# A fused attention and ternary feed-forward kernel: stage kinds shifted per engine by a table, signs on ScalarE, Q units and sums on VectorE, a new order

## The chip, the cores and the metric

The kernel runs on one core of one Trainium2 chip. The metric is the device time of one launch in microseconds (us). Before the change three runs gave 828.2, 834.01 and 834.49, median 834.01. A separate profiled execution took 835.23, of which the span from the first to the last instruction is 833.1.

## What is computed

For x of 4 batches by 512 tokens by 512 features the result is `x + attention(layernorm(x)) + ffn(x)`, in float32. Cut to what matters:

```python
def ternary_quant(w):
    scale = jnp.mean(jnp.abs(w)) + EPS
    q = jnp.clip(jnp.round(w / scale), -1.0, 1.0) * scale
    return w + jax.lax.stop_gradient(q - w)
# attention: q = x@wq (16 heads of 32), k = x@wk, v = x@wv (8 heads), RoPE on q and k,
# scores = q.k / sqrt(32), softmax, out = probs @ v, then out @ wo
up = jnp.einsum('bsd,ed->bse', x, wu)        # 2048 hidden features
gate = jnp.einsum('bsd,ed->bse', x, wg)
hidden = jax.nn.silu(up) * gate
ffn = jnp.einsum('bse,de->bsd', hidden, wd)
out = x + attention(xn) + ffn(xn)            # xn is the layernorm of x
```

All four blocks of keys are kept and the maximum of the two masks is zero everywhere, so the softmax runs over all 512 keys.

A ternary quarter is thus "the weight above theta, below minus theta, or between", with theta half the mean absolute value of the whole matrix.

## The kernel before, in words

The program is written engine by engine, each engine a list of stages in a fixed order, with semaphores between them. The stages are named by tuples. `x`, `xs`, `ln` are the layernorm and the transposed split of x (float16 high and low part). `kv` and `q` are projections of 128 tokens, 12 matmuls each; the 8 heads of such a unit are rotated, split (`khi`, `qhi`) and transposed (`kt`, `qt`). `m` is one head's row maximum for 128 tokens, one matmul and one reduction of 512 columns on VectorE (line 844), 64 per batch; `mrow` collects them. `sum` is the absolute sum of one quarter of a feed-forward matrix (three matrices w = 0, 1, 2 for up, gate and down; four quarters k each), and `th` makes the threshold theta of matrix w out of four sums. `tern` turns a quarter into fp8 signs. `up` and `gate` are a chunk's products, `d` the down product, `at` and `w` the output projection of the attention.

The list `BEFORE` is the startup: all of it must be past on an engine before that engine starts the main loop. The loop has 64 slots, one per batch and head (16 heads a batch). A slot has two halves of scores (line 1077, written `L1077`), two exponentials for each half on ScalarE (lines 663 and 666), a subtraction on VectorE for the low part (line 912, `lo_part`), the values product of the slot before (lines 1120 and 1123), and one feed-forward chunk: up product, tanh, a product on VectorE (918), gate product, one more product on VectorE (925), and two operations on GpSimd (498 and 501). Beside that fixed skeleton the tables `BESIDE` (repeated for each batch) and `FIRST` (batch 0 alone) place the other stages at one of seven positions of a slot. Every engine reads the same tables, so a stage stands at the same place in each engine's queue.

Three slots named in `EXTRA` take a second feed-forward chunk. Ternary quarters go over the weights twice on VectorE: `x < -theta` (786), then `(x > theta) - that` (790). The absolute sums are all on ScalarE (648). Q units are rotated on GpSimd (462, 467, 468) after ScalarE has copied them out of PSUM (613); the four K units of batch 0 are rotated on VectorE (800, 807, 808). The three projection weights share one stage `wqkv` (739, 746 to 754, 557, 759). Banks of PSUM are handed to stages in turn, in the order of the tables.

The last stages, `LAST`, come after the last slot's values product: the transposes of the last four heads, and four output products of 12 matmuls each (1034), each with an addition on VectorE (879) and a store.

## Time and profile before

| what | value |
|---|---|
| profiled execution | 835.23 us |
| its span | 833.1 us |
| PE, DVE, ACT, POOL busy | 716.0, 570.9, 498.6, 497.7 us |
| mean granted clock of TensorE | 0.945 of full |
| first scores of the main loop | 86.7 us |
| last values product starts | 811.26 us |

PE is TensorE's matmuls, DVE is VectorE, ACT is ScalarE, POOL is GpSimd, SP is the queue that issues the transfers. The page gives busy time by engine over the whole span. Since the program has a startup, a ramp with batch 0's one-time work, a steady part and an end, shares by stretch tell more: each stretch has its own engine that is full. A clock of 0.5 in a stretch is the 1.2 GHz level of TensorE, 1.0 the 2.4 GHz level; between them, part of the stretch was at either.

### The profile page before, as it was taken

How to read it: one execution, taken by the hardware profiler on the slowest of the kernel's cores; microseconds unless marked ns; L12 is line 12 of the kernel's file. 1: busy time of each engine (PE TensorE's matmuls, PEld its weight loads, DVE VectorE, ACT ScalarE, POOL GpSimd, SP SyncE). 2: the span in 40 equal slices, each digit the busy share in tenths (PEclk: the TensorE clock that was granted, in tenths of full speed). 3: DMA queues.
4: the chain of work that ended last, by engine and by line, in shares of the span. 5: the costliest groups of instructions: out<-in, count | busy, mean ns of one | idle time of the engine just before them, and what ended most of it. 6: DMA issues, size and time to landing. Idle time of an engine off the chain costs nothing.

```text
span 833.1 us, 14393 instructions
## 1 busy us (share of the span) xinstructions
PE 716.0 (86%) x5550; PEld 381.7 (46%) x5550; DVE 570.9 (69%) x838; ACT 498.6 (60%) x626; POOL 497.7 (60%) x638
## 2 busy tenths in 40 slices
PE   1865768869699898988989999999989999999966
PEld 1441334424454454544555455544555455544432
DVE  5548779977469955875358956895459857876651
ACT  3676535546565656535777566646867477447760
POOL 3150686458984568544896568556986578435720
PEclk9965969989989999999999999999999999999997
DMA  9910101003201010002100000001000000000001
GB/s 324 387 54 1 51 1 51 1 3 106 95 1 52 1 52 2 14 26 65 51 1 2 2 2 2 13 26 65 2 1 2 0 3 1 27 26 2 2 1 50
DMA packets 18467, 32.67 MB, mean 39 GB/s; under 512 B 2400, under 2 KB 3552, under 8 KB 18400
## 3 DMA queue, kind: packets, MB, share of 16 engines
q1 hardware_dynamic: 18400, 31.76, 11.0%
q8 instruction: 44, 0.72, 0.4%
q14 instruction: 23, 0.19, 0.1%
HBM read 27.43 MB, written 4.19 MB: 38 GB/s over the span
## 4 chain that ended last, share of the span: by engine, by line
PE 35%; POOL 17%; DVE 6%; issue 6%; ACT 1%; POOLq 0%; DVEq 0%; ACTq 0%
PE psum L1085 12%; PE psum L1046 7%; PE psum L1034 5%; PE psum L1077 3%; PE psum L1013 3%; POOL hid L498 3%; POOL rope_b L462 2%; POOL rope_a L462 2%; PE psum L1120 2%; POOL hid L501 2%; PE psum L966 2%; POOL tk L473 2%; DVE pp L912 1%; POOL r L468 1%; PE psum L1123 1%
## 5 line engine op out<-in xcount | busy, mean ns | idle before, releaser
L663 ACT ACTIVATE p<-psum,few 128x1024 f32<-128x1024 f32 x128 | 142.9, 1117 | 96.4 <-PE psum L1077 91.4
L844 DVE TENSOR_REDUCE mx<-psum 128x1 f32<-128x512 f32 x256 | 167.3, 682 | 42.5 <-PE psum L1013 42.4
L912 DVE TENSOR_TENSOR pp<-p,pp 128x1024 f16<-128x1024 f32 x128 | 166.4, 1300 | 36.8 <-ACT pp L666 36.8
L666 ACT ACTIVATE pp<-psum,few 128x1024 f16<-128x1024 f32 x128 | 142.1, 1110 | 0.0
L1085 PE MATMUL psum<-xn_t,t_up 128*128 128x512 f16 x512 | 134.0, 388 | 0.0
L498 POOL TENSOR_TENSOR hid<-h,few 128x512 f16<-128x512 f32 x64 | 99.2, 1549 | 54.4 <-DVE h L925 54.1
L1085 PE MATMUL psum<-xn_t,t_gate 128*128 128x512 f16 x512 | 131.4, 385 | 0.0
L1046 PE MATMUL psum<-t_down,hid 128*128 128x512 fp8e4 x512 | 123.8, 386 | 8.0 <-DVE mx L844 5.8
L486 POOL TENSOR_TENSOR norm_s<-osb 128x128 f32<-128x128 f32 x64 | 33.2, 519 | 145.7 <-DVE rden L930 145.6
L976 PE MATMUL psum<-w_qkv,xn_t 128*128 128x256 f16 (+1 forms) x576 | 100.1, 329 | 8.6 <-DVE mx L844 4.8
L1013 PE MATMUL psum<-kst,stq 96*128 96x512 f16 x256 | 89.8, 398 | 14.7 <-DVE mx L844 6.2
L1077 PE MATMUL psum<-stq,kst 98*128 98x512 f16 x256 | 77.6, 384 | 5.2 <-ACT pp L666 5.0
L501 POOL TENSOR_TENSOR hid<-h,hid 128x512 f16<-128x512 f32 x64 | 78.4, 1225 | 5.0
L1046 PEld LDWEIGHTS psum<-t_down,hid 128*128 128x128 f16 x512 | 49.3, 99 | 66.9 <-issue 10.2
L976 PEld LDWEIGHTS psum<-w_qkv,xn_t 128*128 128x128 f16 x576 | 58.6, 103 | 44.7 <-issue 15.9
L1085 PEld LDWEIGHTS psum<-xn_t,t_gate 128*128 128x128 fp8e4 x512 | 50.4, 99 | 62.1 <-issue 5.3
L1085 PEld LDWEIGHTS psum<-xn_t,t_up 128*128 128x128 fp8e4 x512 | 50.1, 99 | 62.0 <-issue 5.7
L871 DVE SCALAR_TENSOR_TENSOR y<-psum,few,y 128x512 f32<-128x512 f32 x64 | 47.8, 747 | 33.2 <-PE psum L1046 33.2
L925 DVE SCALAR_TENSOR_TENSOR h<-th,psum 128x512 f32<-128x512 f32 x64 | 43.9, 686 | 36.8 <-issue 20.6
L1120 PE MATMUL psum<-va,pp 128*128 128x65 f16 x1024 | 62.3, 195 | 6.0 <-DVE pp L912 5.9
L1120 PEld LDWEIGHTS psum<-va,pp 128*128 128x128 f16 x1024 | 51.4, 98 | 18.4 <-DVE pp L912 8.1
L1123 PE MATMUL psum<-va,pp 128*128 128x33 f16 x1024 | 59.9, 179 | 0.0
(125 smaller groups left out, 998.6 us busy)
## 6 DMA issues: line engine op xcount, KB each, us to landing
x_in<-x SPq DMA_DIRECT2D x16, 256.0 KB, 3.3
y<-x SPq DMA_DIRECT2D x16, 256.0 KB, 3.5
out<-y SPq DMA_DIRECT2D x16, 256.0 KB, 2.0
x_in<-w_down_t SPq DMA_DIRECT2D x3, 1024.0 KB, 5.0
hid<-w_up_t SPq DMA_DIRECT2D x2, 1024.0 KB, 9.3
pp<-w_down_t SPq DMA_DIRECT2D x2, 1024.0 KB, 15.3
pp<-wq SPq DMA_DIRECT2D x1, 1024.0 KB, 8.4
a_t<-w_up_t SPq DMA_DIRECT2D x1, 1024.0 KB, 10.7
```

The source lines that it names most:

```text
L498: nc.gpsimd.tensor_tensor(hid[:, n % 8, 0, :], h32[:, n % 2, :], one[:].to_broadcast([P, D]), ALU.mult).then_inc(hid_done, 1)
L501: nc.gpsimd.tensor_tensor(hid[:, n % 8, 1, :], h32[:, n % 2, :], hid[:, n % 8, 0, :], ALU.subtract).then_inc(hid_done, 1)
L663: nc.scalar.activation(p32[:, half, :], scores, ACT.Exp, scale=SC)
L666: nc.scalar.activation(ph[:, n % 2, 2 * half:2 * half + 2, :].rearrange("p a n -> p (a n)"), scores, ACT.Exp, scale=SC).then_inc(exp_done, 1)
L844: nc.vector.tensor_reduce(mx[:, t, h:h + 1], psum[:, bank_of(stage), :], AX.X, ALU.max).then_inc(free[uses[stage][0]], 1)
L912: nc.vector.tensor_tensor(pl[:, n % 2, rows, :].rearrange("p a n -> p (a n)"), p32[:, half, :], ph[:, n % 2, rows, :].rearrange("p a n -> ...
L976: m = nc.tensor.matmul(psum[:, bank_of(stage), 0:hi - lo], xn_t[:, b % 2, xp, c, t * P:(t + 1) * P], w_qkv[:, wp, c, lo:hi], start=k == 0, ...
L1013: nc.tensor.matmul(psum[:, bank_of(stage), :], stq[0:STK, h, t * P:(t + 1) * P], kst[0:STK, b % 2, h // 2, :], start=True, stop=True).then ...
L1046: m = nc.tensor.matmul(psum[:, bank_of(stage), :], hid[:, e % 8, i % 2, t * P:(t + 1) * P], t_down[:, e % ET, :], start=i == 0, stop=i == 7)
L1077: m = nc.tensor.matmul(psum[:, SCORES + k, :], kst[0:ROWS, b % 2, h // 2, kt * P:(kt + 1) * P], stq[0:ROWS, h, :], start=True, stop=True)
L1085: m = nc.tensor.matmul(psum[:, bank, :], w[:, c, e * P:(e + 1) * P], xn_t[:, b % 2, s_, c, :], start=k == 0, stop=k == 7)
L1120: nc.tensor.matmul(psum[:, OUT_BANK, at:end], ph[:, n % 2, kt, q_], v[:, kt, h // 2, :], start=kt == 0, stop=False)
```

## The change

Nothing of the result's definition changes; operations go to other engines and all tables are written anew.

- **Ternary quarters.** The first pass goes to ScalarE as `Sign(x + theta)` (new stage `sign`), the second stays on VectorE, now `min(x > theta, sign)`. VectorE keeps one of its two passes.
- **Sums.** Five of the twelve absolute sums (`SUMS_DVE`) are reductions on VectorE instead of activations on ScalarE.
- **Q units.** Three of the four Q units of batch 0's first group (`TURNED_DVE`) are rotated on VectorE straight from PSUM, without ScalarE's copy and GpSimd's four operations.
- **Projection weights.** `wqkv` is split: K and V weights have their own maxima, exponent and low parts ahead of those of Q. The V part of a `kv` unit is a stage `v` of its own.
- **Shifts by engine.** `LATER` moves kinds of stages by positions on one engine (`plan`), `LATER_BEFORE` does it in the startup (`before`).
- **Order.** `BESIDE`, `FIRST`, `BEFORE`, `EXTRA` and `DOWN_AT` have new contents. More ternary work stands in the startup and slot 0.
- **The end.** The last batch's output products are split: 9 of each 12 matmuls (`early w`) come ahead of the last transposes.

```diff
 FIRST = {
-    0: {0: [("tern", 2, 0), ("m", 0, 0, 29)], 2: [("m", 0, 0, 30)], 4: [("m", 0, 0, 31)], 5: [("tern", 1, 1)]},
...
+    0: {0: [("m", 0, 0, 30)], 1: [("m", 0, 0, 31), ("mrow", 0, 2)], 2: [("sign", 2, 0), ("tern", 0, 1)],
+        3: [("tern", 2, 0), ("tern", 0, 3)]},
...
+SUMS_DVE = ((0, 1), (0, 2), (0, 3), (1, 0), (2, 1))
+TURNED_DVE = (("kv", 0, 0), ("kv", 0, 1), ("kv", 0, 2), ("kv", 0, 3), ("q", 0, 0, 2), ("q", 0, 0, 1), ("q", 0, 0, 0))
...
-EXTRA = (15, 30, 46)
+EXTRA = (13, 22, 54)
...
+LATER = {("ACT", "mrow"): 2, ("ACT", "up"): 2, ("ACT", "x"): 1, ("ACT", "xs"): 1, ("DVE", "up"): 2}
+LATER_BEFORE = {("ACT", "khi"): -1, ("ACT", "v"): 2, ("DVE", "m"): 2, ("DVE", "up"): 4, ("DVE", "v"): 2,
+         ("POOL", "khi"): -7, ("POOL", "qhi"): -7}
...
+def plan(engine):
+    at = [[[] for _ in range(POSITIONS)] for _ in range(B * H + 1)]
+    for n in range(B * H):
+        for pos, stages in enumerate(beside(n)):
+            for stage in stages:
+                slot, place = divmod(n * POSITIONS + pos + LATER.get((engine, stage[0]), 0), POSITIONS)
+                at[min(slot, B * H)][place].append(stage)
+    return at
...
+def before(engine):
+    place = {stage: k + LATER_BEFORE.get((engine, stage[0]), 0) for k, stage in enumerate(BEFORE)}
+    return sorted(BEFORE, key=lambda stage: place[stage])
...
+            if kind == "sign":
+                w, k = at
+                act.wait_ge(theta_done, w + 1)
+                act.wait_ge(raw_in[w][k], 16)
+                if w == 2 and k > 0:
+                    act.wait_ge(again[k], 16)
+                nc.scalar.activation(turned[w][k], raw[w][k].rearrange("p (c n) -> p c n", c=4), ACT.Sign,
+                                     bias=theta[:, w:w + 1], saturate=False).then_inc(sign_done, 1)
...
         def ternary(dve, w, k):
-            dve.wait_ge(theta_done, w + 1)
...
-            nc.vector.tensor_scalar(flat, wide, ntheta[:, w:w + 1], None, ALU.is_lt,
-                                    saturate=False).then_inc(below_done, 1)
...
+            dve.wait_ge(sign_done, signs["sign", w, k] + 1)
             nc.vector.scalar_tensor_tensor(flat, wide, theta[:, w:w + 1], flat, ALU.is_gt,
-                                           ALU.subtract, saturate=False).then_inc(tern_done[w], 1)
+                                           ALU.min, saturate=False).then_inc(tern_done[w], 1)
...
+            if kind == "sum":
+                w, k = at
+                if (w, k) in dve_sums:
+                    dve.wait_ge(raw_in[w][k], 16)
+                    nc.vector.tensor_reduce(sums[:, w, k:k + 1], raw_sum[w][k], AX.X, ALU.add,
+                                            apply_absolute_value=True).then_inc(sum_dve, 1)
...
+            if kind == "early w":
+                for c in range(3):
+                    emptied(pe, ("at", B - 1, c))
+                for t in range(T):
+                    output_product(("w", B - 1, t), range(9))
```

Three places show how instructions move. The first is VectorE's queue around the threshold of the up matrix (`th` of w = 0, the reduction of `sums`). Before, seven maxima stand ahead of it; `mx` is a maximum.

```order
L808 TENSOR_TENSOR r<-osb 128x128
L844 TENSOR_REDUCE mx<-psum 128x1 x7
L764 TENSOR_REDUCE few<-sums 128x1
L766 TENSOR_SCALAR few<-psum 128x1
L769 TENSOR_SCALAR few<-few 128x1
```

Now:

```order
L970 TENSOR_REDUCE sums<-a_t 128x1
L970 TENSOR_REDUCE sums<-kst 128x1
L913 TENSOR_REDUCE mx<-psum 128x1 x6
L831 TENSOR_REDUCE few<-sums 128x1
L833 TENSOR_SCALAR few<-psum 128x1
```

Two sums (quarters 2 and 3 of the up matrix) stand ahead of the first maximum; a third, of quarter 1, stands further up.

The second place is VectorE's queue at the end of the startup and in slot 0, up to the second `lo_part` (`pp<-p,pp`). Before, from the gate and down thresholds on:

```order
L895 TENSOR_SCALAR few<-few 128x1
L844 TENSOR_REDUCE mx<-psum 128x1
L786 TENSOR_SCALAR t_down<-stq,few 128x2048
L790 SCALAR_TENSOR_TENSOR t_down<-stq,few,t_down 128x2048
L844 TENSOR_REDUCE mx<-psum 128x1
L912 TENSOR_TENSOR pp<-p,pp 128x1024
L918 SCALAR_TENSOR_TENSOR th<-th,psum 128x512
L844 TENSOR_REDUCE mx<-psum 128x1
L925 SCALAR_TENSOR_TENSOR h<-th,psum 128x512
L912 TENSOR_TENSOR pp<-p,pp 128x1024
```

Now:

```order
L849 SCALAR_TENSOR_TENSOR t_gate<-x_in,few,t_gate 128x4x512
L849 SCALAR_TENSOR_TENSOR t_gate<-xn_t,few,t_gate 128x4x512
L913 TENSOR_REDUCE mx<-psum 128x1
L987 TENSOR_TENSOR pp<-p,pp 128x1024
...
L849 SCALAR_TENSOR_TENSOR t_up<-hid,few,t_up 128x4x512
L849 SCALAR_TENSOR_TENSOR t_down<-stq,few,t_down 128x2048
L849 SCALAR_TENSOR_TENSOR t_up<-kst,few,t_up 128x4x512
L1000 SCALAR_TENSOR_TENSOR h<-th,psum 128x512
L987 TENSOR_TENSOR pp<-p,pp 128x1024
```

With the two quarters that both have further up, seven quarters are turned by the second `lo_part`, where three were.

The third place is TensorE's end. Before:

```order
L1123 MATMUL psum<-va,pp 128x33 x4
L966 MATMUL psum<-identity,va 128x128 x8
L1034 MATMUL psum<-w_o,a_t 128x512 x48
```

Now:

```order
L1215 MATMUL psum<-va,pp 128x33 x4
L1152 MATMUL psum<-w_o,a_t 128x512 x36
L1042 MATMUL psum<-identity,va 128x128 x8
L1152 MATMUL psum<-w_o,a_t 128x512 x12
```

36 of the 48 output matmuls come ahead of the transposes that wait for GpSimd.

## Rows read from the trace of the kernel before

**Rows 1.** Stretches: length, then busy us (instructions) by engine, PE's clock, DMA share, GB/s.

```profile
core 0: us, PE busy (x) PEld busy (x) DVE busy (x) ACT busy (x) POOL busy (x), PEclk, DMA share, GB/s
0.00:50.10 50.10, 25.19 (x158) 15.79 (x158) 22.84 (x50) 27.40 (x36) 15.90 (x30) 0.96 0.89 318
50.10:86.70 36.60, 23.90 (x91) 10.63 (x91) 27.27 (x49) 23.19 (x26) 6.24 (x11) 0.63 0.04 13
58.80:99.87 41.07, 27.69 (x115) 12.14 (x114) 32.65 (x51) 25.77 (x30) 10.16 (x12) 0.71 0.08 27
99.87:180.00 80.13, 57.47 (x442) 29.33 (x440) 70.33 (x95) 40.27 (x52) 51.55 (x51) 0.89 0.04 14
180.00:270.00 90.00, 78.31 (x588) 42.28 (x587) 60.75 (x73) 51.09 (x70) 67.05 (x80) 0.89 0.18 60
270.00:780.00 510.00, 482.98 (x3885) 258.76 (x3883) 357.36 (x536) 322.78 (x405) 333.27 (x432) 0.99 0.05 16
```

**Rows 2.** Who PE waited for from 99.87 to 180: total us, times, longest.

```profile
PE psum L966 <- POOL tk L473: 5.9, 1, 5.9
PE psum L976 <- DVE mx L844: 4.8, 1, 4.8
PE psum L1046 <- DVE mx L844: 4.5, 3, 2.5
```

**Rows 3.** Timeline of the startup: start, us, engine, line, operation, idle before and its releaser.

```profile
50.76 1.89 DVE L844 TENSOR_REDUCE mx<-psum 128x1 f32<-128x512 f32 x3 [11.03 <-PE psum L1013]
57.76 0.16 DVE L764 TENSOR_REDUCE few<-sums 128x1 f32<-128x4 f32 x1
87.37 1.11 ACT L663 ACTIVATE p<-psum,few 128x1024 f32<-128x1024 f32 x1 [3.26 <-PE psum L1077]
98.43 1.44 DVE L912 TENSOR_TENSOR pp<-p,pp 128x1024 f16<-128x1024 f32 x1 [1.68 <-ACT pp L666]
```

**Rows 4.** Groups by form, whole span: busy us, mean ns of one.

```profile
L648 ACT ACTIVATE va<-p 128x2048 f32<-128x2048 f32 x1 | 1.9, 1911 | 0.0
L739 DVE TENSOR_REDUCE few<-pp 128x1 f32<-128x2048 f32 x1 | 2.3, 2272 | 0.0
L786 DVE TENSOR_SCALAR t_gate<-p,few 128x2048 fp8e4<-128x2048 f32 x1 | 1.3, 1286 | 0.0
L786 DVE TENSOR_SCALAR t_gate<-x_in,few 128x2048 fp8e4<-128x2048 f32 x1 | 1.9, 1928 | 0.0
L790 DVE SCALAR_TENSOR_TENSOR t_gate<-p,few,t_gate 128x2048 fp8e4<-128x2048 f32 x1 | 2.4, 2350 | 0.0
L790 DVE SCALAR_TENSOR_TENSOR t_up<-kst,few,t_up 128x2048 fp8e4<-128x2048 f32 x1 | 3.1, 3126 | 0.0
L790 DVE SCALAR_TENSOR_TENSOR t_down<-x_in,few,t_down 128x2048 fp8e4<-128x2048 f32 x3 | 7.8, 2600 | 0.1
L800 DVE TENSOR_TENSOR osb<-psum,cos_t 128x256 f32<-128x256 f32 x4 | 1.7, 425 | 7.2 <-ACT va L606 7.2
L808 DVE TENSOR_TENSOR r<-osb 128x128 f32<-128x128 f32 x4 | 1.1, 288 | 0.0
L585 ACT ACT_TABLE_LOAD x1 | 1.3, 1283 | 0.7 <-PEq L1183 0.7
```

**Rows 5.** Timeline: a GpSimd operation alone, then one that starts inside a ternary second pass.

```profile
96.18 0.65 POOL L473 TENSOR_TENSOR tk<-r,tk 128x256 f16<-128x256 f32 x1 [0.73 <-ACT tk L563]
...
118.08 2.39 DVE L790 SCALAR_TENSOR_TENSOR t_gate<-xn_t,few,t_gate 128x2048 fp8e4<-128x2048 f32 x1
118.29 2.69 POOL L473 TENSOR_TENSOR tk<-r,tk 128x256 f16<-128x256 f32 x1
```

**Rows 6.** Timeline of the end, after the last values product.

```profile
812.84 0.38 ACT L679 COPY osb<-psum 128x260 f32<-128x260 f32 x1 [2.22 <-PE psum L1123]
815.35 1.03 PE L966 MATMUL psum<-identity,va 128*128 128x128 f16 x8 [2.55 <-POOL va L491]
817.53 12.25 PE L1034 MATMUL psum<-w_o,a_t 128*128 128x512 f16 x48 [1.15 <-issue]
829.83 0.75 DVE L879 SCALAR_TENSOR_TENSOR y<-psum,few,y 128x512 f32<-128x512 f32 x1 [1.84 <-PE psum L1034]
```

More of the change, by code:

```diff
@@ L111, in chunk @@
 def chunk(n):
-    return n + 1 + sum(slot < n for slot in EXTRA)
+    return n + AHEAD + sum(slot < n for slot in EXTRA)
 @lru_cache(None)
 def slot_of(c):
-    return next(n for n in range(-1, B * H) if chunk(n) == c or n in EXTRA and chunk(n) + 1 == c)
+    return next(n for n in range(-AHEAD, B * H) if chunk(n) == c or n in EXTRA and chunk(n) + 1 == c)
 def beside(n):
@@ L176, in count_uses @@
         seen[bank] += 1
-    return uses, units, pool_units, quarters
+    return uses, units, pool_units, dve_units, signs, quarters
 def token_and_head(b, g, j):
     if (b, g) == (0, 0):
-        return j % 16 // 4, j // 16 * 4 + j % 4
+        lo, hi = next(group for group in FIRST_GROUPS.values() if j < T * group[1])
+        return (j - T * lo) // (hi - lo), lo + (j - T * lo) % (hi - lo)
     return j // G8, G8 * g + j % G8
@@ L259, in build @@
         few = sb("few", [P, 40], F32)
-        part, scale, theta, ntheta = (few[:, 3 * k:3 * k + 3] for k in range(4))
+        part, scale, theta = (few[:, 3 * k:3 * k + 3] for k in range(3))
         wmax, wmax_all, wpow, winv = (few[:, 12 + 4 * k:16 + 4 * k] for k in range(4))
@@ L683, in _ @@
         def _(act):
-            for stage in BEFORE:
+            places = plan("ACT")
+            for stage in before("ACT"):
                 stage_act(act, stage)
             for n in range(B * H):
-                at = beside(n)
+                at = places[n]
                 exp_act(act, n, 0)
@@ L1063, in stage_pe, with output_product @@
                 over_partitions(pe, psum[:, bank_of(stage), 0:1], wmax[:, 3:4]).then_inc(full[uses[stage][0]], 1)
+        def output_product(stage, steps):
+            _, b, t = stage
+            if 0 in steps:
+                room(stage)
+            for k in steps:
+                c, (ap, wp) = k // 3, ((0, 0), (0, 1), (1, 0))[k % 3]
+                m = nc.tensor.matmul(psum[:, bank_of(stage), :], a_t[:, ap, c, t * P:(t + 1) * P],
+                                     w_o[:, wp, c, :], start=k == 0, stop=k == 3 * C - 1)
+            if 3 * C - 1 in steps:
+                m.then_inc(full[uses[stage][0]], 1)
         def scores_pe(pe, n, half):
```

278 lines of the change are left out of this document (154 added, 124 removed), and 82 rows, old and new, of tables (BEFORE, BESIDE).

## The prediction

> **What bounds the kernel now.** I read first the stretches [rows 1], because the whole span's shares hide that the program has four regimes. The reader is to see in each which engine has no idle time left. Until 86.7 us the program is not in its main loop; TensorE sits idle for 24.9 of the first 50.1 us and 12.7 of the next 36.6, at a granted clock of 0.63 in the second. From 99.87 to 180 VectorE is busy 70.33 of 80.13 us, and TensorE idles 22.7 at a clock of 0.89. From 180 to 270 TensorE idles 11.7. From 270 to 780 it is busy 482.98 of 510, so no order of work can win more than 27 us there.
>
> Then the waits of TensorE in the VectorE-bound stretch [rows 2]: one of 5.9 us for a GpSimd low part, 4.8 and 4.5 us for VectorE's maxima. Most of what TensorE lacks there comes from behind VectorE's queue. Third the timeline of the startup [rows 3]: the threshold of the up matrix is formed at 57.76, after VectorE had idled 11.03 us before its first maximum; the first exponential of the loop starts at 87.37, the second `lo_part` at 98.43, ending at 99.87. Last the prices by form [rows 4].
>
> The sum is made against the profiled execution, 835.23 us, 1.2 above the median of the runs, 834.01. I call no change whatever lies within 1% of that, 825.7 to 842.3.
>
> **Startup up to the threshold.** ScalarE loses three of the four sums of the up matrix, each 1.91 us [rows 4], and three copies out of PSUM (of the same 256 columns as a rope product of 0.42, so taken at 0.4 each): about 7 us less in front of the threshold in a queue that was busy 27.4 of 50.1 [rows 1]. VectorE takes three reductions of a full quarter, 2.27 each by the nearest row (a maximum over 2048 elements), and three Q units of two products and two sums, 2(0.42 + 0.29) = 1.4 each [rows 4]: 11.0 us, which its idle 11.03 [rows 3] just holds. So the threshold comes at about 51 instead of 58. Bounds: 0 if VectorE's queue is now late itself, 10 us earlier if the Q units shorten the way to the first maximum too. Splitting the projection weights moves the first projection by 2 to 3 us at most, and this is inside the bounds. The transfers run at a share of 0.89 over this stretch [rows 1] in the same order; the later waits in front of some issues I cost at nothing, since the bandwidth and not the issue sets their end; if that cover is gone, the sums and so the threshold are late by the whole gap. Later, two reloads of down quarters go to other buffers and come ahead of a row of maxima on SP's queue; the transfers' share is 0.04 from 99.87 to 180 [rows 1], so they are hidden too. GpSimd loses three Q units and is busy 15.90 of 50.1, which costs nothing either way.
>
> **From the threshold to the second lo_part.** Before, 41.1 us with VectorE busy 32.65 [rows 1]. The change adds two reductions (4.5 us), and turns seven quarters in one pass each, 7 x 2.35 = 16.5 us, instead of three in two passes, 3 x (1.29 + 2.35) = 10.9 [rows 4], and a second pair of `mrow` operations, below 1 us. That makes 43.7 us of busy VectorE; with a few waits for TensorE and ScalarE, 46. ScalarE gets up to five more signs here, at 1.91 each by the row of the absolute sum of the same size, against three sums that left; busy 25.77 of 41.07 before, it holds that, though signs stand right ahead of the first exponential. The end of the second `lo_part` comes at 51 + 46 = 97, against 99.87: **-3 us** for both stretches together (-10 to +4), but four more quarters are done by then.
>
> **The ramp, 99.87 to 180.** Before, five quarters are turned here in two passes, 3.6 us each by the shorter rows, 5.0 by the longer (1.93 + 3.13) [rows 4], 18 to 25 us of VectorE. Now only one is left, 2.35 to 3.1. VectorE's 70.33 falls to about 51, and TensorE with 57.47 becomes the fuller engine. Of its 22.7 us idle I take 14 away and leave 9: about 4 at the steady part's rate (27 of 510), and 5 for waits whose cause stays, as the one for GpSimd: **-14 us**. Bounds: -6, the 4.8 and a part of the 4.5 of [rows 2], and -22, all of it.
>
> One of these waits needs care. A GpSimd operation that takes 0.65 alone took 2.69 when it started inside a second pass of 2.39, and ended with it [rows 5]. The second pass is the one that stays. The Trainium skill, SBUF — State Buffer, in its section on the two separate sides of SBUF, says that a VectorE instruction with two SBUF inputs locks out a GpSimd instruction that reads SBUF. By that rule, with which the trace agrees (2.69 against 0.65), a part of the 5.9 us would stay and the ramp would give less, which is the first rival.
>
> **180 to 270.** Four quarters are left in both versions; they lose the first pass, 1.3 to 1.9 each, and their second pass is 2.60 [rows 4]: VectorE -6, ScalarE +6 in a stretch where it has 39 us idle [rows 1]. TensorE idles 11.7; **-3 us** (-8 to 0).
>
> **270 to 780.** No operation is added or taken away. `at`, `mrow`, `x` and `xs` come a position or two later on ScalarE, the maxima and `d` products stand elsewhere, and the extra chunks move from slots 15, 30, 46 to 13, 22, 54. All I can say from the trace is that 27 us of idle TensorE bound the gain; the likeliest is that one order does as well as the other: **-1 us** (-8 to +8).
>
> **The end.** Now TensorE waits from 812.84 to 815.35 for the normalisation on GpSimd, then does 48 matmuls in 12.25 us [rows 6]. With 36 of them ahead, 9.2 us of work start at 812.84, past 815.35, and end at 822.0; the transposes and the copy take 2.2 as before (815.35 to 817.53), the last 12 matmuls 3.1 at the same mean: 827.3 instead of 829.78. The four additions of 0.75 now crowd behind them and the four stores of one size leave together, which gives back about half a microsecond: **-2 us** (-4 to 0). The clock is low there in both versions, so I use the measured 12.25, not a rate at the full clock.
>
> **Sum.** -3 -14 -3 -1 -2 = -23, 835.23 - 23 = **812 us**.
>
> **Rivals.**
>
> - *The second passes still block GpSimd.* Each quarter in the ramp costs GpSimd up to 2.04 us (2.69 - 0.65) [rows 5] and five quarters are now packed into the end of the startup and slot 0, where GpSimd does the Q units of slots 0 and 1. Then the ramp gives only the 6 of its lower bound and the crowd in slot 0 eats the 3 us in front: 835.23 - 6 - 3 - 1 - 2 = 823. For it: the row; against it: four fewer quarters stand in the ramp. 0.15.
> - *The order is laid out well for the steady part too.* Then 270 to 780 gives its bound of 8 more and the ramp 18: about 800. For it: TensorE idles 27 there. 0.15.
> - *The gain stays in VectorE.* VectorE was not the last wait, but TensorE at a clock of 0.63 to 0.89 [rows 1] stays so, or signs on ScalarE ahead of the first exponential take the place of the passes. The five signs and two sums between threshold and loop then make the loop start at the old 87; only 5 us from the ramp and the end are left: 830. 0.10.
> - *Slower: ScalarE late in the steady part.* ScalarE runs four exponentials a slot, and what it does later by a position now holds back a bank or a transposed operand that TensorE's in-order queue needs. With 48 slots after batch 0 each microsecond of it per slot is 48. It decides the sign at 0.5 us a slot (24 against 23), and over 1% at 0.7: 48 x 0.7 - 23 = +11, 846. For it: the exponentials are already what TensorE's scores wait behind in a slot; against it: ScalarE has 187 of 510 us idle [rows 1]. 0.05.
> - *Sign doesn't share a table with the exponential.* One table load of 1.28 us is in the trace [rows 4]. If each of 12 signs needed two, that would be 31 us on ScalarE and a time near 835. The instruction stream of the changed kernel has one table load, so I give this 0.01.
>
> The forecast has 0.54.
>
> **How the numbers follow.** Range: the forecast with its bounds, each term rarely at its end together, is 803 to 822; the first rival adds 823, the second 800, the third 830. 801 to 829 leaves out about 0.2. Faster by over 1% (below 825.7): forecast, first and second rival nearly whole, 0.80. Same: the third rival and the upper part of the first, 0.14. Slower: 0.06.
>
> **What would show it.** The first threshold reduction near 51 and the first exponential near 80; the second `lo_part` ending near 97; from there to the start of slot 7, 66 us instead of 80 with TensorE idle under 10; VectorE's quarter at one pass of 2.35; signs of about 1.9; the last output matmul 16 us after the start of the last values product instead of 18.5. The forecast is wrong if TensorE's clock or idle time from 100 to 180 is as it was, or if TensorE's busy share from 270 to 780 falls below 0.94.

## The result, and the profile after

The changed kernel takes 770.12 us (median of five runs, 766.37 to 771.38) against 828.52 for the kernel before (five runs, 826.43 to 834.49). The ratio is 0.9285, 95% interval 0.9248 to 0.9321. The forecast was 812 with a range of 801 to 829: the direction was right, the size was not, and the time lies 31 us below the range.

The profiled executions took 766.37 (span 764.6) and 835.23 (span 833.1). So the profiles differ by 68.5 us of span and the medians by 58.4: the profile of before stands 6.7 above its later median, that of after 3.8 below its own.

First the page of after: busy time by engine, and TensorE's clock in 40 slices.

```profile
PE 694.0 (91%) x5552; PEld 374.4 (49%) x5552; DVE 572.3 (75%) x844; ACT 507.4 (66%) x625; POOL 493.4 (65%) x626
PEclk9996898999999999999999999999999999999998
```

VectorE is as busy as before (570.9), but TensorE is 22 us less busy for the same matmuls (5550 recorded before, 5552 after). Its share rose from 86 to 91%.

The windows show where the time went, with the columns of [rows 1]. The first five are of before, cut at the first exponential of slot 0, of slot 7, of batch 1 (slot 16) and of slot 63; then the same five stretches of after.

```profile
0.00:87.40 87.40, 49.74 (x252) 26.75 (x253) 50.82 (x101) 50.61 (x63) 22.85 (x40) 0.82 0.54 191
87.40:179.80 92.40, 68.11 (x500) 35.23 (x499) 79.79 (x105) 47.66 (x60) 58.96 (x60) 0.89 0.05 16
179.80:302.10 122.30, 106.63 (x808) 56.10 (x806) 89.02 (x117) 70.61 (x91) 83.91 (x100) 0.92 0.16 53
302.10:804.80 502.70, 474.53 (x3864) 254.77 (x3862) 343.86 (x509) 322.96 (x406) 328.66 (x432) 0.99 0.04 14
804.80:833.10 28.30, 16.96 (x130) 8.89 (x130) 7.38 (x10) 6.77 (x8) 3.28 (x8) 0.82 0.10 38
```

```profile
0.00:80.10 80.10, 46.59 (x263) 25.20 (x264) 67.69 (x121) 50.90 (x55) 17.48 (x29) 0.88 0.59 209
80.10:162.10 82.00, 68.09 (x516) 35.52 (x515) 72.36 (x102) 55.59 (x67) 61.14 (x65) 0.93 0.13 42
162.10:263.40 101.30, 96.78 (x791) 52.05 (x792) 82.22 (x107) 73.64 (x92) 76.75 (x94) 1.00 0.14 43
263.40:739.20 475.80, 466.53 (x3865) 253.68 (x3862) 343.04 (x507) 321.39 (x407) 334.76 (x432) 1.00 0.05 15
739.20:764.60 25.40, 15.98 (x122) 7.97 (x122) 7.01 (x10) 5.88 (x8) 3.28 (x8) 0.86 0.11 42
```

Against the terms of the forecast, in us of span:

| stretch | forecast | measured | idle of TensorE | its busy time |
|---|---|---|---|---|
| up to slot 7 (startup and ramp) | -17 | -17.7 | -14.5 | -3.2 |
| slots 7 to 15 (against "180 to 270") | -3 | -21.0 | -11.1 | -9.9 |
| batches 1 to 3 (against "270 to 780") | -1 | -26.9 | -18.9 | -8.0 |
| the end | -2 | -2.9 | -1.9 | -1.0 |
| sum | -23 | -68.5 | -46.5 | -22.0 |

The part that was worked out from durations came out within a microsecond, against this profile. The two parts that hang on the order of the work hold 44 of the 45.5 us that are missing.

The rows are cut where the experiments below are read; the forecast's own stretches end elsewhere. In before, slot 13 begins at 269.6 and slot 60 at 786.3, so "180 to 270" is slots 7 to 12 and "270 to 780" is slots 13 to 59. By these slots the first went from 89.8 to 71.0 us, -18.8, of which 8.1 are idle time of TensorE; the second went from 516.7 to 487.6 us, -29.1, of which 21.5 are idle time.

One reserve: the kernels below that keep the old order have batches 1 to 3 of the same length as the profile of before, to 0.2 us, and the two with an unsplit end (e3 and e7) have 28.1 and 28.3 us there, as it has. So the 6.7 us by which that profile is above its median most likely lie ahead of batch 1. Against a median run of before, the first two rows together would be about -32 and not -38.7, for a forecast of -20. How the 6.7 us divide between them is not shown.

The timeline of the startup and ramp, to be held against [rows 3] and [rows 5]: the threshold of the up matrix, a sign, a ternary pass, the first exponential, the blocked GpSimd operations beside a pass on VectorE, and the second `lo_part`.

```profile
50.19 0.14 DVE L831 TENSOR_REDUCE few<-sums 128x1 f32<-128x4 f32 x1
...
63.61 1.99 ACT L714 ACTIVATE t_gate<-p,few 128x2048 fp8e4<-128x2048 f32 x1
...
68.56 2.34 DVE L849 SCALAR_TENSOR_TENSOR t_gate<-p,few,t_gate 128x2048 fp8e4<-128x2048 f32 x1
...
80.13 1.10 ACT L729 ACTIVATE p<-psum,few 128x1024 f32<-128x1024 f32 x1
...
87.26 0.73 POOL L509 TENSOR_TENSOR rope_a<-src,cos_t 128x256 f32<-128x256 f32 x1
87.27 2.86 DVE L849 SCALAR_TENSOR_TENSOR t_up<-hid,few,t_up 128x2048 fp8e4<-128x2048 f32 x1
87.94 2.78 POOL L509 TENSOR_TENSOR rope_b<-src,sin_t 128x256 f32<-128x256 f32 x1
...
95.90 1.54 DVE L987 TENSOR_TENSOR pp<-p,pp 128x1024 f16<-128x1024 f32 x1
```

The forecast had 51, 1.9, 2.35 and 80 for the first four, and an end of the `lo_part` at 97: it is 97.44. From there to slot 7 it had 66 us with TensorE idle under 10 and VectorE busy for about 51; it is 64.7 with TensorE idle for 8.9 and VectorE busy for 55.3.

The end, to be held against [rows 6]:

```profile
745.67 0.40 PE L1212 MATMUL psum<-va,pp 128*128 128x65 f16 x4 [3.70 <-DVE pp L987]
...
747.05 9.72 PE L1152 MATMUL psum<-w_o,a_t 128*128 128x512 f16 x36
756.61 0.61 PE L1042 MATMUL psum<-identity,va 128*128 128x128 f16 x8
758.41 2.75 PE L1152 MATMUL psum<-w_o,a_t 128*128 128x512 f16 x12 [1.19 <-ACT a_t L699]
```

The last output matmul ends 15.5 us after the last values product began (forecast 16, before 18.5).

### The profile page after: what moved, and what is told of

Its sections match the earlier page's. It is cut to its first block, busy times and chain, and to the rows that moved or that the text cites. A ratio compares the mean times of both kernels' runs of the same rounds, so it can differ in the third digit from the quotient of the medians.

```text
span 764.6 us, 14412 instructions
## 1 busy us (share of the span) xinstructions
PE 694.0 (91%) x5552; PEld 374.4 (49%) x5552; DVE 572.3 (75%) x844; ACT 507.4 (66%) x625; POOL 493.4 (65%) x626
## 4 chain that ended last, share of the span: by engine, by line
PE 62%; POOL 17%; DVE 11%; issue 6%; ACT 3%; DMA 1%; DVEq 0%; SPq 0%; POOLq 0%; ACTq 0%
PE psum L1177 21%; PE psum L1127 11%; PE psum L1052 6%; PE psum L1152 5%; PE psum L1169 5%; PE psum L1091 5%; PE psum L1212 3%; PE psum L1042 3%; DVE mx L913 3%; POOL rope_b L509 2%; PE psum L1215 2%; POOL r L515 2%; POOL hid L545 2%; POOL r L514 2%; POOL hid L548 2%
## 5 line engine op out<-in xcount | busy, mean ns | idle before, releaser
L729 ACT ACTIVATE p<-psum,few 128x1024 f32<-128x1024 f32 x128 | 142.8, 1115 | 99.5 <-PE psum L1169 96.9
L987 DVE TENSOR_TENSOR pp<-p,pp 128x1024 f16<-128x1024 f32 x128 | 170.0, 1328 | 44.5 <-ACT pp L732 44.5
L1177 PE MATMUL psum<-xn_t,t_up 128*128 128x512 f16 x512 | 131.0, 385 | 4.4 <-DVE t_up L849 4.4
L1177 PE MATMUL psum<-xn_t,t_gate 128*128 128x512 f16 x512 | 128.4, 379 | 0.0
L1127 PE MATMUL psum<-t_down,hid 128*128 128x512 fp8e4 x512 | 121.0, 379 | 3.5 <-POOL hid L548 2.1
L533 POOL TENSOR_TENSOR norm_s<-osb 128x128 f32<-128x128 f32 x64 | 30.3, 473 | 121.9 <-DVE rden L1005 121.9
L545 POOL TENSOR_TENSOR hid<-h,few 128x512 f16<-128x512 f32 x64 | 90.3, 1410 | 10.6 <-DVE h L1000 10.5
L1052 PE MATMUL psum<-w_qkv,xn_t 128*128 128x256 f16 (+1 forms) x576 | 94.8, 319 | 1.3 <-issue 1.1
L1091 PE MATMUL psum<-kst,stq 96*128 96x512 f16 x256 | 87.3, 395 | 6.7 <-DVE mx L913 3.0
L548 POOL TENSOR_TENSOR hid<-h,hid 128x512 f16<-128x512 f32 x64 | 79.9, 1248 | 5.0
L520 POOL TENSOR_TENSOR tk<-r,tk 128x256 f16<-128x256 f32 x48 | 41.0, 856 | 33.3 <-ACT tk L614 33.0
L1212 PEld LDWEIGHTS psum<-va,pp 128*128 128x128 f16 x1024 | 50.7, 97 | 17.7 <-DVE pp L987 8.2
```

The costliest lines, as they stand in the source:

```text
L545: nc.gpsimd.tensor_tensor(hid[:, n % 8, 0, :], h32[:, n % 2, :], one[:].to_broadcast([P, D]), ALU.mult).then_inc(hid_done, 1)
L548: nc.gpsimd.tensor_tensor(hid[:, n % 8, 1, :], h32[:, n % 2, :], hid[:, n % 8, 0, :], ALU.subtract).then_inc(hid_done, 1)
L729: nc.scalar.activation(p32[:, half, :], scores, ACT.Exp, scale=SC)
L987: nc.vector.tensor_tensor(pl[:, n % 2, rows, :].rearrange("p a n -> p (a n)"), p32[:, half, :], ph[:, n % 2, rows, :].rearrange("p a n -> ...
L1052: m = nc.tensor.matmul(psum[:, bank_of(stage), 0:hi - lo], xn_t[:, b % 2, xp, c, t * P:(t + 1) * P], w_qkv[:, wp, c, lo:hi], start=k == 0, ...
L1091: nc.tensor.matmul(psum[:, bank_of(stage), :], stq[0:STK, h, t * P:(t + 1) * P], kst[0:STK, b % 2, h // 2, :], start=True, stop=True).then ...
```

## What makes slots 7 to 15 shorter

Who TensorE waited for in slots 7 to 15, the two largest: first before (179.8 to 302.1), then after (162.1 to 263.4).

```profile
PE psum L966 <- POOL tk L473: 7.9, 3, 5.1
PE psum L966 <- DVE m_tok L859: 5.0, 2, 3.0
```

```profile
PE psum L1042 <- DVE m_tok L928: 1.4, 2, 1.0
PE psum L1042 <- POOL tk L520: 1.1, 2, 0.7
```

A gap costs more than its length. In before, TensorE's timeline where slot 7 begins, and the windows of the same place (columns of [rows 1]):

```profile
178.84 0.39 PE L1013 MATMUL psum<-kst,stq 96*128 96x512 f16 x1 [3.96 <-DVE mx L844]
...
183.51 0.59 PE L966 MATMUL psum<-identity,m_tok 128*16 128x128 f16 x4 [1.99 <-DVE m_tok L859]
184.04 5.30 PE L976 MATMUL psum<-w_qkv,xn_t 128*128 128x512 f16 x12
```

```profile
178.00:179.00 1.00, 0.16 (x1) 0.11 (x2) 1.00 (x3) 0.00 (x0) 0.00 (x0) 1.00 0.00 0
179.00:180.00 1.00, 1.00 (x4) 0.34 (x3) 1.00 (x4) 0.15 (x1) 0.46 (x1) 0.68 0.00 0
176.00:180.00 4.00, 1.16 (x4) 0.46 (x5) 4.00 (x6) 0.92 (x2) 0.49 (x2) 0.92 0.00 0
180.00:184.00 4.00, 2.01 (x8) 0.61 (x6) 3.33 (x6) 1.97 (x2) 3.77 (x5) 0.50 0.00 0
184.00:188.00 4.00, 4.00 (x12) 1.48 (x11) 0.00 (x0) 0.57 (x1) 0.47 (x1) 0.50 0.16 33
188.00:192.00 4.00, 4.00 (x29) 2.07 (x28) 1.92 (x3) 2.23 (x4) 2.17 (x2) 0.80 0.65 236
```

TensorE waits 4.0 us, up to 178.84, and its granted clock falls right behind that: 1.00 until 179, 0.68 in the next microsecond, then 0.50, its 1.2 GHz level. The wait of 2.0 us comes inside the slow stretch. The clock is back at 1.00 from 190 on, after matmuls without a gap since 183.51. The 12 matmuls of a projection take 5.30 us in the slow stretch and 2.75 at a clock of 1.00 in after (one row, 156.34). Gaps of this size did not all cost the same: the slow stretch is about 10 us long here, about 3.4 us at a wait of 3.9 in e1 (328.15) and about 6.8 us at one of 3.7 in after (745.67). A mean clock of 0.92 over 122.3 us is 0.16 of it, 19.6 us, at the lower level, which takes 9.8 us of work away; the busy time is 9.9 shorter now that the clock is 1.00 (17 fewer matmuls fall in the stretch, and 16 more in the one ahead of it). The forecast counted idle time alone.

## The experiments

The seven columns of numbers below are read from the first exponential of each slot in each kernel's profile: the first of all, then lengths. "Rest" is what follows the first exponential of slot 63. All ran against before, whose median was 827.2 to 828.5 in each comparison.

| kernel | median | first | slots 0-6 | 7-15 | batch 1 | 2 | 3 | rest |
|---|---|---|---|---|---|---|---|---|
| before | 828.5 | 87.4 | 92.5 | 122.3 | 189.7 | 181.3 | 131.6 | 28.3 |
| e3 new order alone | 828.0 | 85.8 | 96.9 | 122.6 | 180.0 | 176.8 | 134.4 | 28.1 |
| e13 old order, two passes | 833.2 | 81.2 | 97.0 | 127.3 | 188.2 | 181.6 | 132.7 | 24.3 |
| e2b old order | 816.6 | 79.4 | 80.9 | 126.8 | 189.8 | 181.5 | 131.6 | 24.5 |
| e2c old order, early quarters | 813.7 | 80.3 | 83.2 | 120.9 | 189.8 | 181.4 | 131.6 | 24.4 |
| e14 e2c with the shift | 815.5 | 78.7 | 82.9 | 121.3 | 189.8 | 181.5 | 131.6 | 24.5 |
| e15 old table beside | 811.3 | 80.0 | 80.7 | 122.5 | 186.1 | 181.0 | 136.4 | 25.6 |
| e1 no shifts | 784.9 | 80.4 | 86.2 | 101.9 | 179.5 | 176.3 | 135.0 | 25.8 |
| e12 shift mrow and up | 785.9 | 79.7 | 85.6 | 102.2 | 180.9 | 175.8 | 134.3 | 25.5 |
| e11 shift x and xs | 768.7 | 79.7 | 81.6 | 101.4 | 174.1 | 169.0 | 134.4 | 25.8 |
| e4 two passes | 782.0 | 80.7 | 89.1 | 107.8 | 174.1 | 169.0 | 134.4 | 25.8 |
| e16 old quarters | 783.7 | 80.6 | 81.9 | 115.0 | 175.2 | 169.0 | 134.4 | 25.9 |
| e17 old quarters, two passes | 795.7 | 81.0 | 88.4 | 121.6 | 175.9 | 169.0 | 132.7 | 25.4 |
| e9 old down places | 780.4 | 80.0 | 84.3 | 107.9 | 174.2 | 169.9 | 136.6 | 24.5 |
| e8 old extra chunks | 775.3 | 80.3 | 83.3 | 100.5 | 178.3 | 174.0 | 133.9 | 24.3 |
| e7 unsplit end | 773.0 | 80.7 | 83.2 | 101.5 | 174.1 | 169.0 | 135.3 | 28.3 |
| e5 sums on ScalarE | 772.2 | 82.3 | 81.9 | 102.0 | 174.1 | 169.1 | 134.7 | 25.8 |
| after | 770.1 | 80.1 | 82.0 | 101.3 | 174.1 | 168.9 | 132.7 | 25.4 |
| n1 extra chunks 13, 22 | 763.2 | 79.9 | 82.0 | 101.8 | 174.1 | 169.0 | 129.5 | 24.9 |
| n2 extra chunk 13 | 764.6 | 80.5 | 79.0 | 102.1 | 172.2 | 172.2 | 132.3 | 23.3 |

### The moved work without the order, and the order without the moved work

**e2b_old_order**: the changed kernel with the old tables of the loop (the edit in words; `FIRST`, with the places of the ternary quarters, stays as changed).

```diff
-BESIDE, EXTRA, DOWN_AT of the change; LATER = {("ACT", "mrow"): 2, ...}
+BESIDE, EXTRA, DOWN_AT of before, ("v", b, t) behind each ("kv", b, t); LATER = {}
```

> The changed kernel with the loop's order of before: BESIDE, EXTRA and DOWN_AT as before (a v stage right behind its kv) and no shifts by engine in the loop. Startup, signs, sums, Q units and the end stay as changed. Theory O (the order of the loop's stages holds most of what the ramp and the steady part won beyond the forecast): batches 1 to 3 fall back to their old lengths, 27 us longer in all, and a part of batch 0's 31 comes back: about 805 us. Theory E (operations moved between engines hold it, through less work on VectorE and a higher clock in batch 0, and the steady part was just a slow profile of the old kernel): within 1% of the changed kernel, 770 to 778.

816.62 us, ratio 0.9858 (0.9765 to 0.9952). Both theories missed. Slot 7 opens at 160.2; slots 7 to 15 take 126.8, 4.5 more than before, and the batches behind them are as long as before: 189.8, 181.5, 131.6.

**e3_new_order_alone**: the kernel before with three of the new tables. The places of the ternary quarters stay old, and the shifts by engine are not in it.

```diff
-BESIDE, EXTRA, DOWN_AT of before
+BESIDE, EXTRA, DOWN_AT of the change, without the ("v", b, t)
```

> The kernel before with only the new BESIDE, EXTRA and DOWN_AT (the v stages dropped, since there they are a part of kv). Startup, two ternary passes on VectorE, sums and Q units as before. Theory O: batches 1 to 3 gain their 27 us here too, batch 0 gains little as long as VectorE is full there: about 800 us. Theory E: no change, 825 to 832.

828.02 us, ratio 0.9978 (0.9939 to 1.0017): nothing. In its profile, held against that of before, batches 1 to 3 gain 11.4 us and slots 0 to 15 are 4.7 longer; since the medians are equal, the stretches ahead of batch 1 give the rest back too, by the reserve above. So the moved work alone is worth 12 us (14 in the next kernel) and these three tables alone 0. Both together, still without the shifts, are worth 43 (e1, 784.9), and 58 with the shifts.

**e2c_old_order_early_quarters**: e2b with two down quarters turned ahead of slot 7.

```diff
-    5: {3: [("sign", 2, 2)]},
-    6: {5: [("sign", 2, 1)]},
-    7: {0: [("tern", 2, 2)], 2: [("tern", 2, 1)]},
+    4: {3: [("sign", 2, 1)]},
+    5: {0: [("tern", 2, 1)], 3: [("sign", 2, 2)]},
+    6: {1: [("tern", 2, 2)]},
```

> The changed kernel with the loop order of before and no shifts, as in the earlier run, but the down matrix' quarters 1 and 2 turned one to two slots earlier, since the old order needs quarter 1 in slot 7. If that misfit is what made slot 7 of batch 0 take 24 us and hid the gain of the operations' moves: batch 0 falls from 207.6 to 197 or less, 806 us. If the old order itself holds batch 0 back: 812 to 818, batch 0 at 202 or more.

813.69 us, ratio 0.9807 (0.9746 to 0.9869), as the second theory had it. It is 3 us better than e2b, which the intervals allow to be nothing; in e2b's slot 7 TensorE had stood 4.9 us before a down product, and here it does not. Held against the profile of before it comes near the forecast, stretch by stretch: -16.3 up to slot 7 (forecast -17), -1.4 in slots 7 to 15 (-3), +0.2 behind them (-1), -3.9 at the end (-2). The gain, though, is 14 us by the medians and not 23: the forecast was counted down from a profile that was above its median, so that its nearness to 813.7 is partly luck.

### Which work and which table

**e4_two_passes**: the changed kernel with both ternary passes on VectorE again.

```diff
-nc.scalar.activation(turned[w][k], raw, ACT.Sign, bias=theta[:, w:w + 1], ...)
+nc.vector.tensor_scalar(flat, wide, ntheta[:, w:w + 1], None, ALU.is_lt, ...)
-nc.vector.scalar_tensor_tensor(flat, wide, theta[:, w:w + 1], flat, ALU.is_gt, ALU.min, ...)
+nc.vector.scalar_tensor_tensor(flat, wide, theta[:, w:w + 1], flat, ALU.is_gt, ALU.subtract, ...)
```

> The changed kernel with both ternary passes on VectorE and none on ScalarE, as before the change; all tables as changed. Theory O: seven quarters by the second lo_part cost 7 x 1.3 = 9 us more on a full VectorE there, the other five are partly hidden: 780 to 787. Theory E: VectorE is full again through batch 0 and the clock falls: 795 to 805.

782.03 us, ratio 0.9411 (0.9344 to 0.9477). Nearly all of the 12 us lies in batch 0: 7.1 in slots 0 to 6, 6.5 in slots 7 to 15.

**e13_old_order_two_passes**: the same edit in e2c.

> The kernel of e2c (changed startup, old order in the loop, down quarters early) with both passes of every ternary quarter on VectorE. The same edit cost 12 us in the new order (e4 against the changed kernel). Theory one, VectorE is the last wait of batch 0 in either order, so the signs are worth as much: 813.7 + 12 = 826, ratio 0.997, batch 0 at 216. Theory two, in the old order TensorE waits in batch 0 for what stands beside the attention, whoever does the signs, and they are worth half or less: 816 to 820, ratio 0.988, batch 0 at 207 to 210.

833.17 us, ratio 1.0066 (1.004 to 1.0092). The signs are worth 19.5 us in the old order, more than in the new: both theories missed. Without the signs the new startup begins the loop 6 us sooner than before and loses 9.5 in batch 0.

**e5_sums_on_act**: `SUMS_DVE = ()`.

> The changed kernel with all twelve absolute sums on ScalarE, as before. The order and the rest as changed. If ScalarE's queue sets the threshold and the first exponential, three sums more (6.3 us) stand in front of the threshold and two more behind it: the first exponential comes 8 to 10 us later and the time is 777 to 780. If VectorE's queue is what the startup waits for, the five reductions (11.4 us) taken from it make up for that: 768 to 773.

772.18 us, ratio 0.9297 (0.9249 to 0.9344), in the second range. The first exponential comes 2.2 us later and nothing else moves; the medians differ by 2 us, which is no more than the intervals allow. The threshold comes at 52.4, where it was 50.2 in after and 57.8 in before. So the sums bring 2.2 of the 7.6 us that the threshold gained, and the signs leave it where it is (50.0 in e4). The other 5.4 us belong to the Q units, the split projection weights and the startup's order, which no run takes apart.

**e15_old_beside_alone**: e2b with the new `EXTRA` and `DOWN_AT`.

> The kernel of e2b (changed startup, old order in the loop, no shifts) with the new places of the extra chunks and of the down products; only the table of what stands beside the attention is still the old one. If the parts of the order add up (old down places cost 9 us and old chunk places 5 in the changed kernel): 816.6 - 14 = 803, ratio 0.969, batch 0 at 198. If the new places pay only with the new table: 812 to 818, ratio 0.984. If the new table alone did the work, they might even cost here: 820.

811.3 us, ratio 0.9798 (0.9742 to 0.9854), just under the second expectation. Against e1, only the table `BESIDE` differs: it is worth 26 us, 20.6 of them in slots 7 to 15. TensorE's waits there tell how the two halves of the change depend on each other. First e3 (new table, old work), then e15 (old table, moved work):

```profile
PE psum L967 <- DVE mx L845: 4.5, 1, 4.5
PE psum L1078 <- DMA stq<-m_row: 3.3, 1, 3.3
PE psum L1047 <- DVE va L835: 2.8, 1, 2.8
PE psum L967 <- POOL tk L474: 2.7, 3, 1.4
```

```profile
PE psum L1041 <- POOL tk L519: 6.1, 3, 3.1
PE psum L1126 <- issue: 4.0, 1, 4.0
```

At a wait for "issue" the profile names nothing that released the engine. With the new table the waits for GpSimd's low parts shrink from 7.9 to 2.7, and waits for VectorE take their place; with the moved work alone those for GpSimd stay. Only both leave neither.

**e16_old_quarters** and **e17_old_quarters_two_passes**: the last ternary quarters in their old slots, in the changed kernel and in e4.

```diff
-    7: {0: [("tern", 2, 2)], 2: [("tern", 2, 1)]},
-    8: {3: [("sign", 1, 3)], 5: [("tern", 1, 3)]},
...
-    12: {0: [("tern", 2, 3)], 6: [("womax",)]},
+    7: {1: [("tern", 2, 1)], 3: [("sign", 1, 3)], 6: [("tern", 1, 3)]},
...
+    9: {0: [("tern", 2, 2)]},
...
+    11: {0: [("tern", 2, 3)]},
```

> The changed kernel with the last ternary quarters in the slots of before: down 1 in slot 7, up 3 in slot 7, down 2 in slot 9, down 3 in slot 11 (now down 2 and down 1 in slot 7, up 3 in slot 8, down 3 in slot 12), each sign two or three positions ahead. Theory, the new table of what stands beside the attention needs down 2 early, which separate buffers for its reload allow: slots 7 to 15 take 110 us or more instead of 101, 779 us, ratio 0.941. Rival, the places don't matter as long as VectorE has one pass of each: 770 to 772, ratio 0.930.

> The same old slots for the last quarters, with both passes of each on VectorE. e4 (both passes, new slots) took 782.0, its slots 7 to 15 108 us; the kernel of before with the new order alone 123. Theory, the places of the quarters are what is between 108 and 123: slots 7 to 15 at 118 to 123, 793 us, ratio 0.958. Rival, it is something of the startup that is carried on, and the places are worth little: 782 to 785, ratio 0.946.

783.74 us, ratio 0.9446 (0.9409 to 0.9483), and 795.68, ratio 0.9585 (0.9535 to 0.9635), both as the theory had it or a little more. The edit costs 13.6 us. It moves four quarters of 2.3 to 2.9 us each: down 2 goes two slots later, up 3 and down 3 about one slot earlier, down 1 one position earlier. It also moves the stages of the output weight (`womax`, `woexp`, `wolo`) by one to six positions, so not all of the 13.6 us is the quarters'. The window of e16's slots 7 to 15, and TensorE's longest waits in it:

```profile
162.50:277.50 115.00, 101.89 (x791) 54.12 (x790) 81.38 (x107) 74.83 (x94) 79.14 (x95) 0.95 0.12 38
```

```profile
PE psum L1169 <- DMA stq<-m_row: 3.7, 1, 3.7
PE psum L1042 <- DVE mx L913: 2.3, 1, 2.3
PE psum L1091 <- DVE mx L913: 2.3, 1, 2.3
```

VectorE has 81.38 us of work as in after (82.22), and yet TensorE idles 13.1 against 4.5, and its 791 matmuls take 101.89 against 96.78 at a clock of 0.95 against 1.00. The longest wait, 3.7 us, is not for a quarter. The row maxima of batch 1 are ready for their transfer at 267.6, but SP issues it at 272.6: in SP's queue it stands behind the loads of the next x, which wait until `wolo` has read the shared buffer `x_in` (VectorE, 268.4 to 270.7). In after `wolo` is one position earlier, the transfer goes out at 259.4, and TensorE waits 0.5 us. e3 and e17, which have `wolo` in its old place, wait 3.3 and 3.9. No run moves the quarters alone.

**e9_old_down**: `DOWN_AT = ((1, 3), (1, 5), (2, 5), (3, 5))`. **e8_old_extra**: `EXTRA = (15, 30, 46)`.

> The changed kernel with the groups of down products at the positions of before ((1,3), (1,5), (2,5), (3,5)), everything else as changed. Theory, their places don't matter much, since TensorE has the operands long before: 771, ratio 0.930. Rival, TensorE's in-order queue has something to do during the waits for VectorE only where the down products stand now: 780, ratio 0.941, about 0.15 us a slot in batches 1 to 3.

> The changed kernel with the extra chunks of the FFN at slots 15, 30 and 46 as before, everything else as changed. Theory, the steady part gained from the places of the maxima and the Q units beside them, and the move of the chunk only moved work from batch 2 to batch 3: 770 to 773, ratio 0.930, batch 0 near 180, batch 1 near 175, batch 2 near 174, batch 3 near 129. Rival, the extra chunks had stood where the steady part had no room, and this is what the order brought in batches 1 and 2: 780, ratio 0.941, batches 1 and 2 together 10 us longer.

780.37 us, ratio 0.9411 (0.9375 to 0.9448): the rival's time but not its mechanism, since batches 1 and 2 are unchanged; slots 7 to 15 lose 6.6, slots 0 to 6 2.3, batch 3 3.9. And 775.33, ratio 0.9356 (0.9323 to 0.9389): 4.2 us in batch 1 for the chunk's place, and 5.1 in batch 2, whose third chunk is simply moved to batch 3 by the change.

### The shifts by engine

**e1_no_shift**: `LATER = {}`. **e11_xs_shift_only**: `LATER = {("ACT", "x"): 1, ("ACT", "xs"): 1}`. **e12_mrow_up_shift_only**: the other three entries. **e14_old_order_shift**: e2c with the shift of e11.

> The changed kernel without the shifts by engine in the loop (LATER empty), everything else as changed. Theory O1 (the tables' contents matter, the shifts are a detail): 770 to 775. Theory O2 (the shifts themselves are what takes waits away, since they let ScalarE copy an mrow or x one or two positions after TensorE): at least 785, with TensorE waiting for VectorE and GpSimd in batches 1 and 2 as before, 18 us instead of 4.

> The changed kernel with only two of its five shifts: x and xs one position later on ScalarE. Theory X (ScalarE's casts of the next batch's x stand in front of an exponential and wait for VectorE; one position later the exponential goes first): the 14.8 us of the missing shifts are nearly all won back, 770 to 774, and slot 4 of batch 1 is 11 us again, not 15.6. Theory M (it is mrow and up): no change from the kernel without shifts, 783 to 788.

> The changed kernel with only the other three shifts, mrow and up on ScalarE and up on VectorE. Theory X: 780 to 785, slot 4 of batch 1 stays at 15.6 us. Theory M: 770 to 774.

> The kernel of e2c with ScalarE coming to x and xs a position later, which was worth 16 us in the new order (e1 against e11). Theory: the shift repairs a wait that only the new order makes; in the old order ScalarE's longest wait for xs is 2.8 us: 812 to 815, ratio 0.982, batch 1 at 189 to 190. Rival, the shift is good in any order: 5 us less in each of batches 0 to 2, 799, ratio 0.965.

784.9 (ratio 0.945, 0.9377 to 0.9523), 768.65 (0.9263, 0.9214 to 0.9311), 785.92 (0.9467, 0.942 to 0.9513), 815.53 (0.9852, 0.9797 to 0.9907). One position for `x` and `xs` on ScalarE is worth 15 to 16 us, in the new order alone; the other shifts nothing. The mechanism is in ScalarE's timeline. The end of slot 20 in e1, then the same cast in after, where it stands behind the first exponentials of slot 21:

```profile
325.46 0.62 ACT L636 CAST x_tok<-xs 128x512 f16<-128x512 f32 x1 [7.75 <-DVE xs L801]
325.98 1.11 ACT L729 ACTIVATE p<-psum,few 128x1024 f32<-128x1024 f32 x1
```

```profile
316.59 1.11 ACT L729 ACTIVATE p<-psum,few 128x1024 f32<-128x1024 f32 x1 [3.96 <-PE psum L1169]
...
320.38 0.62 ACT L636 CAST x_tok<-xs 128x512 f16<-128x512 f32 x1 [1.68 <-DVE xs L801]
320.91 0.68 ACT L740 ACTIVATE th<-psum,few 128x512 f32<-128x512 f32 x1
```

In e1 a cast of 0.62 us waits 7.75 us for the layernorm at the head of ScalarE's queue, with an exponential behind it. TensorE, which needs that exponential, then waits in batch 1:

```profile
PE psum L1169 <- ACT pp L732: 3.9, 1, 3.9
```

In after that row is gone. Batch 2 of e1 has a wait of 5.0 us for the same reason, and batch 3, which prepares no next x, gains only 0.6 from the shift. In e2c ScalarE's longest wait for `xs` is 2.8 us in batch 1 and 3.5 in the whole loop, which the shift does not need to mend.

### The end, and a faster version

**e7_no_early_w**: all output products behind the last transposes.

```diff
-LAST = [("early w",), ("at", B - 1, 3), ...]
+LAST = [("at", B - 1, 3), ...]
```

> The changed kernel with all 48 products of the last output projection behind the last transposes, as before the change. The prediction took 2 us for the split (bounds 0 and 4). By it: 772, ratio 0.931, and the last output matmul ends 18 us after the start of the last values product instead of 15.5. Rival, something else covers the wait: 770, ratio 0.9285.

773.0 us, ratio 0.933 (0.9298 to 0.9363); the rest after slot 63 is 28.3 against 25.4. The split is worth 2.9, forecast 2.

**n1_extra_13_22** and **n2_extra_13**: `EXTRA = (13, 22)` and `EXTRA = (13,)`.

> The changed kernel with two extra chunks of the FFN instead of three (slots 13 and 22; the one of slot 54 is left to slot 60, among the last slots, where no other chunk stood). Theory: in the last slots of the changed kernel TensorE waits for exponentials, and a chunk there fills those gaps, so slot 54 gets 3 us shorter and slot 60 grows by less: 767 us, ratio to before 0.926, batch 3 at 130 instead of 132.7. Rival, no gap is left there: 770, ratio 0.9285. Rival, the down products of that chunk come right before the output projection and are waited for: 774, the end stage 4 us longer.

> The changed kernel with one extra chunk of the FFN (slot 13) instead of three. With two (slots 13 and 22) the time was 763.2, 7 us below the changed kernel, since the chunk went to a slot among the last ones in which TensorE waited. Theory: the next of the last slots has a gap too, at least 1 us: 760 to 762, ratio 0.919. Rival, the gaps are used up and the chunk's down products stand before the end: 765, ratio 0.924.

763.2 us, ratio 0.9216 (0.9188 to 0.9244), and 764.63, ratio 0.9241 (0.9202 to 0.9281). One extra chunk less beats both kernels, by 7 us at the medians. The profiles show 3.2 of it in batch 3 and 0.5 in the rest. TensorE's waits for the last `lo_part`s, from 680 on, in after and in n1:

```profile
PE psum L1212 <- DVE pp L987: 6.3, 4, 3.7
```

```profile
PE psum L1212 <- DVE pp L987: 3.7, 3, 2.0
```

The profile of n1 lies at its median and that of after 3.8 below its own, so the other half is in executions of after that were not profiled. Their median run has a granted clock of 0.969 over the whole kernel against 0.975 in the profile; where the slower stretches stand in it is open. A second chunk less gives nothing more: slots 0 to 6, batch 1 and the rest win 6.5, batches 2 and 3 lose 6.0.

## Why the prediction was right, and where it failed

**Startup and ramp: right against the profile that it was counted from.** -17.7 for a forecast of -17, by its own steps: one pass and not two, the threshold at 50.2, VectorE's idle time filled by sums and Q units (it has no gap left ahead of its first maximum, where there were 11.03 us). e2b and e2c hold it in the old order too (slot 7 at 160.2 and 163.6, forecast 163). The nearness of the number is partly luck. Up to batch 1 a median run of before needs about 302.1 - 6.7 = 295.4 us; e2c, with the old order, needs 284.5. That is 11 us less, where the forecast had 20 for these stretches. Within the term the shares were less even than thought: the signs carry the ramp (slots 0 to 6 grow by 7 to 14 us in e4 and e13), the sums 2 us of the startup, and 5 us of it are not taken apart. VectorE's work in the ramp was put at 51 us and is 55.3.

**"270 to 780: one order does as well as the other", -1 us (-8 to +8): failed.** It is -26.9 for batches 1 to 3, and -29.1 by the forecast's own stretch. Of the 26.9, e3 has 11.4 from the tables alone; the shift of `x` and `xs`, which the prediction took up only as a danger, has 13.3 (e1 against e11, batches 1 to 3); the remaining 2 are within what the last batch differs from profile to profile (132.7 or 134.4 with the same tables). Its cap, "no order of work can win more than 27 us there", was wrong too: it counted idle time and left out the clock, which [rows 1] has at 0.99. Of the 29.1 us, 21.5 are idle time and 7.6 are busy time. In batches 1 to 3 as many matmuls (3864 and 3865) take 8.0 us less, at a clock of 1.00 where it was 0.99. "One order does as well as the other" was a choice without a row behind it. The rows that would have corrected it were there: in batches 1 and 2 TensorE waited 6.9 us for GpSimd's `tk`, 3.7 for `m_tok`, 2.5 for `y`, and the change moves each of these.

**"180 to 270", -3 us (-8 to 0): failed.** It is -21 in slots 7 to 15, -18.8 of it in slots 7 to 12, which are the forecast's stretch. Its working counted what leaves VectorE and left out both the order and the clock: the gain is more than the 11.7 us of idle time there, since [rows 1] has the stretch at a clock of 0.89, and it is 1.00 now. The order needs the moved work and the moved work needs the order: slots 7 to 15 are 0.3 longer than before with the new tables alone (e3), 4.5 longer or 1.4 shorter with the moved work alone (e2b, e2c), and 20.4 shorter with both and no shifts (e1). Taking one part back costs, in slots 7 to 15: the table `BESIDE` 20.6 (e15 against e1), the places of the quarters and of the output weight 13.7 (e16), the second pass 6.5 (e4), the down places 6.6 (e9). They add up to 47 for a gain of 21, so they are not all terms of one sum. The second and the third do add: 13.7 + 6.5 = 20.2, and with both back the stretch is 20.3 longer (e17, 121.6; before, 122.3), so that all of the gain is gone. What does not add is the new table `BESIDE` and the moved work: neither gains anything worth naming there without the other. Each part taken back leaves waits behind, and with them the clock: of e16's 13.7 us, 8.6 are idle time (by the timeline 3.2 of it, 3.7 - 0.5, is `wolo`'s place) and 5.1 are the slower matmuls.

**The end: right.** -2.9 for -2.

**The rivals.** "The order is laid out well for the steady part too" was the right mechanism at a third of its size, 800. "The second passes still block GpSimd" happened and cost little: a product of 0.73 us took 2.78 beside a pass, and two more took 2.44 and 2.56. The Trainium skill, SBUF — State Buffer, in its section on the two separate sides of SBUF, says that a VectorE instruction with two SBUF inputs and a GpSimd instruction that reads SBUF exclude each other. The trace agrees (2.78 against 0.73). But TensorE waited only 3.2 us for GpSimd's `tk` in the whole ramp, against 5.9 [rows 2]. "ScalarE late in the steady part" did not happen with the shift; without it ScalarE was held up by 7.75 us at the end of slot 20, and the shift is what removes that: the edit that this rival feared is worth 15 us. The sign costs 1.99 us and brings no table load.

**The range.** It reached 801 by adding 8 us for the steady part. The idle time before was 28 us there and 16 in slots 7 to 15: a lower end that takes most of both would have been about 775, by idle time alone, and the range would have said that the order was unknown.
